# Four graph layers: relu of the normalised rows, casts, splits, biases and first turn moved to other engines

**Profile.** One profiled execution on the slowest core, in us unless ns is written; L12 is line 12 of the kernel. 1 busy time (PEld: TensorE's weight loads), 2 busy tenths in 40 slices (PEclk: granted clock), 3 DMA queues, 4 the chain that ended last, 5 costly groups with the idle time before them and its releaser, 6 DMA issues.

```text
span 1301.7 us, 39386 instructions
## 1 busy us (share of the span) xinstructions
PE 1163.3 (89%) x15385; PEld 966.6 (74%) x15385; DVE 1046.3 (80%) x2913; ACT 996.1 (77%) x2824; POOL 944.5 (73%) x1606
## 2 busy tenths in 40 slices
PE   3589999989999999999999999999999999999855
PEld 3367877777778777878777887778787788787743
DVE  3478888878888888888888888888888888888752
ACT  2367888788878878878887788778887888788652
POOL 1357777877877787778778777877787778777540
PEclk8689999999999999999999999999999999999996
DMA  5026656676766677766667666676566667665661
GB/s 179 9 50 107 118 114 119 138 123 120 128 131 131 119 135 131 127 120 137 130 110 131 134 129 131 122 132 130 120 134 131 131 120 134 131 130 111 119 115 48
DMA packets 508346, 156.52 MB, mean 120 GB/s; under 512 B 472064, under 2 KB 508160, under 8 KB 508160
## 3 DMA queue, kind: packets, MB, share of 16 engines
q1 hardware_dynamic: 508160, 154.00, 62.4%
HBM read 19.73 MB, written 16.78 MB: 28 GB/s over the span
## 4 chain that ended last, share of the span: by engine, by line
POOL 37%; DVE 24%; ACT 17%; PE 10%; DMA 8%; issue 4%; SPq 1%; POOLq 0%; DVEq 0%
DMA h_t<-h_rows 6%; ACT head_hi L1062 6%; POOL xn L1196 5%; POOL head_lo L1200 4%; POOL head_lo L1206 4%; POOL head_lo L1209 4%; POOL head_lo L1203 4%; DVE h_rows L889 3%; POOL rstd L1189 3%; ACT h_rows L1018 3%; DVE head_nmax L842 3%; DVE head_nmax L838 3%; DVE head_nmax L835 3%; POOL rstd L1220 3%; POOL xn L1193 3%
## 5 line engine op out<-in xcount | busy, mean ns | idle before, releaser
L385 PE MATMUL ps<-w_hi,h_t 128*128 128x256 f16 (+1 forms) x512 | 141.1, 276 | 7.8 <-DMA h_t<-h_rows 7.6
L386 PE MATMUL ps<-h_t,w_hi 128*128 128x256 f16 x512 | 140.9, 275 | 0.0
L387 PE MATMUL ps<-h_t,w_lo 128*128 128x256 f16 x512 | 140.8, 275 | 0.0
L385 PE MATMUL ps<-h_t,w_hi 128*128 128x256 f16 x512 | 140.8, 275 | 0.0
L386 PE MATMUL ps<-w_lo,h_t 128*128 128x256 f16 (+1 forms) x512 | 140.5, 274 | 0.0
L387 PE MATMUL ps<-w_hi,h_t 128*128 128x256 f16 (+1 forms) x512 | 140.2, 274 | 0.0
L385 PE MATMUL ps<-w_hi,agg_hi 128*128 128x256 f16 x512 | 140.1, 274 | 0.0
L386 PE MATMUL ps<-w_lo,agg_hi 128*128 128x256 f16 x512 | 139.7, 273 | 0.0
L387 PE MATMUL ps<-w_hi,agg_lo 128*128 128x256 f16 x512 | 139.4, 272 | 0.0
L1200 POOL TENSOR_TENSOR head_lo<-head_prob,head_hi 128x512 f16<-128x512 f32 x64 | 74.2, 1159 | 84.4 <-ACT head_hi L1062 84.4
L1062 ACT ACTIVATE head_hi<-head_prob 128x2048 f16<-128x2048 f32 x64 | 122.8, 1920 | 0.0
(11 more groups left out here) (192 smaller groups left out, 4956.2 us busy)
## 6 DMA issues: line engine op xcount, KB each, us to landing
x<-in_x SPq DMA_DIRECT2D x64, 256.0 KB, 3.1
out<-x SPq DMA_DIRECT2D x64, 256.0 KB, 2.7
h_t<-h_rows SPq DMA_TRANSPOSE x128, 3.1
head_t_hi<-head_hi SPq DMA_TRANSPOSE x64, 4.6
head_t_lo<-head_lo SPq DMA_TRANSPOSE x64, 4.3
mix_t<-mix_rows SPq DMA_TRANSPOSE x64, 3.0
w_f<-in_w SPq DMA_DIRECT2D x1, 256.0 KB, 2.8
w3t_f<-in_w_t SPq DMA_DIRECT2D x1, 256.0 KB, 3.1
```

What stands on the lines that cost most here:

```text
L385: pe.matmul(o, lh, rh, start=start, stop=False)
L386: pe.matmul(o, lh, rl, start=False, stop=False)
L387: return pe.matmul(o, ll, rh, start=False, stop=stop)
```

**Old kernel.**

| | before |
|---|---|
| time, median of 3 runs (lowest to highest) | 1293.63 us (1293.18 to 1296.23) |
| profiled execution, its span | 1303.47 us, 1301.7 us |
| TensorE busy, matmuls | 1163.3 us (89%), 15385 |
| VectorE busy | 1046.3 us (80%) |
| ScalarE busy | 996.1 us (77%) |
| GpSimd busy | 944.5 us (73%) |
| DMA packets, share of 16 engines | 508160, 62.4% |
| chain that ended last | POOL 37%, DVE 24%, ACT 17%, PE 10%, DMA 8% |

**Computes.**

```python
for L0..L3: h = max(layernorm(x), 0); x = x + layer(h)
# L0: one-head attention: h @ W (256 -> 128), masked leaky-relu logits,
#     softmax over neighbours, concat([alpha @ hW, hW])
# L1: deg * (h @ Wi.T + b) + adj @ (h @ Wj.T)
# L2: eight heads of 32: q, k, v = h @ W.T + b; softmax(mask(q k / sqrt(32))) @ v; @ Wo.T + bo
# L3: one-head attention as L0 with W (256 -> 256), attention @ Wh
```

**Patch.**

- Normalisation: before, GpSimd computed (x - mean) * rstd in two halves, and ScalarE took the relu with the cast (VectorE the remainder). Now ScalarE computes relu(rstd * x + shift) in two halves, and GpSimd casts the result and subtracts for the remainder. VectorE computes variance + eps and the shift.
- Layer 0: the rows go through a transposing DMA as two-byte parts, and the feature matmul is three two-byte products instead of one in four bytes.
- Heads: the exponentials are written back into their PSUM banks; the cast (now one per bank) and the remainder (VectorE instead of GpSimd) read them there. The normalised head mix also stays in PSUM until it is cast and split by halves.
- Biases of layers 1 and 2's output are added to x by GpSimd and no longer by matmuls.
- The setup of constants follows the first group's statistics, and adjacency loads are issued by ScalarE.
- PSUM banks are allotted anew and every engine's order of pieces is new.

```diff
-        t0_ps = ps[5]
-        f0_ps = ps[3]
-        r0_ps = ps[5]
-        p0_ps = ps[2]
-        s0_ps = ps[2]
-        ag0_ps = ps[3]
-        ag1_ps = ps[6]
-        m1_ps = ps[3]
-        q_ps = ps[4]
...
+        f0_ps = ps[5]
+        r0_ps = ps[4]
+        p0_ps = ps[3]
+        s0_ps = ps[6]
+        ag0_ps = ps[5]
+        ag1_ps = ps[7]
+        m1_ps = ps[7]
+        q_ps = ps[3]
+        k_ps = ps[7]
+        v_ps = ps[6]
+        sc0_ps = ps[0]
+        sc1_ps = ps[4]
+        sc2_ps = ps[1]
+        sc3_ps = ps[2]
+        sh0_ps = ps[5]
+        sh1_ps = ps[3]
+        pr_ps = ps[6]
+        f30_ps = ps[1]
+        f31_ps = ps[0]
+        r3_ps = ps[4]
...
+            def move0(g):
+                sp.wait_ge(rows_lo0_done, g + 1)
+                sp.dma_start(h0_t[g % 2][:, :, :], h0_rows[g % 2][:, :, :, :].rearrange("p h b d -> p (h b d)"), transpose=True).then_inc(move0_done[g % 2], 16)
...
+                if g >= 2:
+                    sp.wait_ge(make_value_done, g - 1)
...
-            def turn0_0(g):
-                pe.wait_ge(norm0_0_done, g + 1)
-                if g >= 3:
-                    pe.wait_ge(head_exp_2_done, g - 2)
-                turn(t0_ps, xn0[g % 2], 0)
-
-            def turn0_1(g):
-                pe.wait_ge(norm0_1_done, g + 1)
-                turn(t0_ps, xn0[g % 2], 1).then_inc(turn0_1_done, 1)
...
+                pe.wait_ge(move0_done[g % 2], 16 * (g // 2) + 16)
                 for b in range(GROUP):
                     for c in range(KC):
-                        last = pe.matmul(f0_ps[:, b * F0W:(b + 1) * F0W], h0t[g % 2][:, (c * GROUP + b) * P:(c * GROUP + b + 1) * P], w0_f[:, c, :],
-                                         start=(c == 0), stop=(c == KC - 1))
+                        last = triple(f0_ps[:, b * F0W:(b + 1) * F0W], h0_t[g % 2][:, b * KC + c, :], h0_t[g % 2][:, (GROUP + b) * KC + c, :], w0_hi[:, c, :], w0_lo[:, c, :],
+                                      start=(c == 0), stop=(c == KC - 1))
                 last.then_inc(feat0_done, 1)
...
-                pe.matmul(m1_ps[:, :].rearrange("p (b n) -> p b n", b=GROUP), deg_rows[:, :], b1_rows[:, :].unsqueeze(1).to_broadcast([P, GROUP, D]),
...
-                pe.matmul(pr_ps[:, :].rearrange("p (b n) -> p b n", b=GROUP), unit_rows[:, 0:P], out_rows[:, :].unsqueeze(1).to_broadcast([P, GROUP, D]),
-                          start=True, stop=False)
...
+            def setup():
+
+                link(dve.memset(unit_rows[:, :], 0.0))
...
+            def add_eps0(g):
+                dve.wait_ge(mean_var0_done, g + 1)
+                dve.tensor_scalar(vareps0[g % 2][:, :], moments0[g % 2][:, :, 1], EPS, None, ALU.add).then_inc(add_eps0_done, 1)
+
+            def shift0(g):
+                dve.wait_ge(power0_done, g + 1)
+                dve.scalar_tensor_tensor(nshift0[g % 2][:, :], moments0[g % 2][:, :, 0], -1.0, rstd0[g % 2][:, :], ALU.mult, ALU.mult).then_inc(shift0_done, 1)
+                if g == 0:
+                    setup()
...
-            def relu_lo1(g):
-                dve.wait_ge(relu_hi1_done, g + 1)
-                dve.scalar_tensor_tensor(h1_lo[g % 2][:, :, :], xn1[g % 2][:, :, :], 0.0, h1_hi[g % 2][:, :, :], ALU.max, ALU.subtract).then_inc(relu_lo1_done, 1)
...
+            def split_head_0(g):
+                dve.wait_ge(keep_head_0_done, g + 1)
+                dve.tensor_tensor(head_lo[g % 2][:, 0, :], sc0_ps[:, :], head_hi[g % 2][:, 0, :], ALU.subtract).then_inc(split_head_0_done, 1)
...
-            def split_out(g):
-                dve.wait_ge(keep_out_done, g + 1)
-                dve.tensor_tensor(mix_rows[g % 2][:, 1, :, :], heads[g % 2][:, :, :], mix_rows[g % 2][:, 0, :, :], ALU.subtract).then_inc(split_out_done, 1)
+            def split_out_0(g):
+                dve.wait_ge(keep_out_0_done, g + 1)
+                dve.tensor_tensor(mix_rows[g % 2][:, 1, 0, :].rearrange("p (h d) -> p h d", h=HEADS), sh0_ps[:, 0:HEADS * (DH + 1)].rearrange("p (h d) -> p h d", h=HEADS)[:, :, 0:DH], mix_rows[g % 2][:, 0, 0, :].rearrange("p (h d) -> p h d", h=HEADS), ALU.subtract).then_inc(split_out_0_done, 1)
...
+            def norm0_0(g):
+                act.activation(relu0[g % 2][:, 0, :], x[g % XBUF][:, 0, :], ACT.Relu, bias=nshift0[g % 2][:, 0:1], scale=rstd0[g % 2][:, 0:1]).then_inc(norm0_0_done, 1)
...
-                    last = act.activation(head_prob[:, 0, j * P:(j + 1) * P], sc0_ps[:, j * P:(j + 1) * P], ACT.Exp, bias=head_nmax[g % 2][:, 0, j:j + 1])
+                    last = act.activation(sc0_ps[:, j * P:(j + 1) * P], sc0_ps[:, j * P:(j + 1) * P], ACT.Exp, bias=head_nmax[g % 2][:, 0, j:j + 1])
...
-            def cast_heads(g):
-                act.wait_ge(head_exp_3_done, g + 1)
-                act.activation(head_hi[:, :, :], head_prob[:, :, :], ACT.Copy).then_inc(cast_heads_done, 1)
...
+            def keep_head_0(g):
+                act.wait_ge(head_exp_0_done, g + 1)
+                act.activation(head_hi[g % 2][:, 0, :], sc0_ps[:, :], ACT.Copy).then_inc(keep_head_0_done, 1)
...
+            def keep_out_0(g):
+                act.wait_ge(head_norm_0_done, g + 1)
+                act.activation(mix_rows[g % 2][:, 0, 0, :].rearrange("p (h d) -> p h d", h=HEADS), sh0_ps[:, 0:HEADS * (DH + 1)].rearrange("p (h d) -> p h d", h=HEADS)[:, :, 0:DH], ACT.Copy).then_inc(keep_out_0_done, 1)
...
-            def norm0_0(g):
-                pool.wait_ge(power0_done, g + 1)
-                pool.tensor_scalar(xn0[g % 2][:, 0, :], x[g % XBUF][:, 0, :], nmean0[g % 2][:, 0:1], rstd0[g % 2][:, 0:1], ALU.add, ALU.mult).then_inc(norm0_0_done, 1)
...
+            def rows_hi0(g):
+                pool.wait_ge(norm0_0_done, g + 1)
+                pool.tensor_scalar(h0_rows[g % 2][:, 0, :, :], relu0[g % 2][:, :, :], 1.0, 0.0, ALU.mult, ALU.add).then_inc(rows_hi0_done, 1)
+
+            def rows_lo0(g):
+                pool.wait_ge(rows_hi0_done, g + 1)
+                pool.tensor_tensor(h0_rows[g % 2][:, 1, :, :], relu0[g % 2][:, :, :], h0_rows[g % 2][:, 0, :, :], ALU.subtract).then_inc(rows_lo0_done, 1)
...
+            def add_deg_bias(g):
+                if g == 0:
+                    pool.wait_ge(bias_ready, 1)
+                pool.tensor_tensor(x[g % XBUF][:, :, :], x[g % XBUF][:, :, :], deg_b1[:, :].unsqueeze(1).to_broadcast([P, GROUP, D]), ALU.add).then_inc(add_deg_bias_done, 1)
...
-            def split_head_0(g):
-                pool.wait_ge(cast_heads_done, g + 1)
-                pool.tensor_tensor(head_lo[:, 0, :], head_prob[:, 0, :], head_hi[:, 0, :], ALU.subtract)
...
+            def add_out_bias(g):
+                if g == 0:
+                    pool.wait_ge(bias_ready, 2)
+                pool.tensor_tensor(x[g % XBUF][:, :, :], x[g % XBUF][:, :, :], out_bias[:, :].unsqueeze(1).to_broadcast([P, GROUP, D]), ALU.add)
```

More of the change, by code:

```diff
@@ L191, in build @@
         power0_done = sem("power0_done")
+        shift0_done = sem("shift0_done")
         norm0_0_done = sem("norm0_0_done")
-        norm0_1_done = sem("norm0_1_done")
-        turn0_1_done = sem("turn0_1_done")
-        relu_hi0_done = sem("relu_hi0_done")
+        rows_hi0_done = sem("rows_hi0_done")
+        rows_lo0_done = sem("rows_lo0_done")
+        move0_done = [sem(f"move0_done_{k}") for k in range(2)]
         feat0_done = sem("feat0_done")
@@ L308, in _ @@
             sp.dma_start(w0_f[:, :, 0:F0], rows(w0)).then_inc(w0_loaded, 16)
[L310 to L320, removed]
+            sp.dma_start(bqk[:, :], b_qk).then_inc(bias_loaded, 16)
             sp.dma_start(b1_row[:, :], b1.partition_broadcast(P)).then_inc(bias_loaded, 16)
             sp.dma_start(bo_row[:, :], b_o.partition_broadcast(P)).then_inc(bias_loaded, 16)
-            sp.dma_start(bqk[:, :], b_qk).then_inc(bias_loaded, 16)
+            sp.dma_start(bv_col[:, :], b_v).then_inc(w_loaded["o"], 16)
+            sp.dma_start(w_f[:, :, COL_WO:COL_WO + D], rows(w_o)).then_inc(w_loaded["o"], 16)
+            sp.dma_start(a3_f[:, :, :], rows(a3)).then_inc(w_loaded["3"], 16)
+            sp.dma_start(w3t_f[:, :, :], rows(w3_t)).then_inc(w_loaded["3"], 16)
+            sp.dma_start(w_f[:, :, COL_W3:COL_W3 + D], rows(w3)).then_inc(w_loaded["3"], 16)
             sp.dma_start(w_f[:, :, COL_WJ:COL_WJ + D], rows(w_j)).then_inc(w_loaded["j"], 16)
             sp.dma_start(w_f[:, :, COL_WI:COL_WI + D], rows(w_i)).then_inc(w_loaded["i"], 16)
+            load(1).then_inc(x_moved[1 % XBUF], 16)
             sp.dma_start(w_f[:, :, COL_WQ:COL_WQ + D], rows(w_q)).then_inc(w_loaded["q"], 16)
@@ L491, in message_0 @@
                         triple(m1_ps[:, 0 * D:1 * D], agg_hi[g % 2][:, 0, at], agg_lo[g % 2][:, 0, at], w_hi[:, c, col:col + D], w_lo[:, c, col:col + D],
-                                      start=False, stop=False)
+                                      start=(part == 0 and c == 0), stop=(part == 1 and c == KC - 1))
             def message_1(g):
@@ L501, in message_1 @@
```

(173 more changed lines are left out.)

525 lines of the change are left out of this document (225 added, 300 removed).

**Effect.** Faster: a run takes 4.0% less time than it did.

The kernel after takes 1241.61 us (median of 4 runs, 1239.11 to 1243.77) against 1293.41 us before on the same chip: a ratio of 0.9595 with a 95% interval of 0.9567 to 0.9622, 51.8 us less. The forecast was 17 us less.

A forecast was written before the change was run, and what follows sets the result against it. TensorE was taken to bound the kernel at 18.7 us a group; VectorE would take over at 17.7 us, 18.4 with 4% idle, so 64 groups save about 17 us: 1276 us, range 1235 to 1312.

The forecast's parts named there:

- TensorE binds: Steady stretch of the kernel before: TensorE, busy 17.6 of 18.7 us a group (94%), sets the time.
- with VectorE 2.6 us behind: Steady stretch before: VectorE, busy 16.1 us a group, comes next after TensorE.
- an idle share: Kernel after: 4% of VectorE idle, making its 17.7 us of work a group of 18.4 us.
- TensorE's relief: TensorE's busy time per group: net about -1.5 us, from 17.6 to 16.1.
- The first layer's exchange: TensorE per group: transposes (0.65 us) and four-byte feature matmuls (1.12) go, twelve two-byte matmuls (1.0) come in.
- The bound passes to VectorE: Steady stretch after: VectorE at 17.7 us a group becomes the limit, ahead of ScalarE 16.7 and TensorE 16.1.
- The mis-sized terms of the sum: VectorE's losses and gains per group, net +1.6 us to 17.7, giving 18.4 us with 4% idle.
- the eight tiny ones: Eight tiny instructions added to VectorE per group, put at 0.13 us each from the reciprocal's 0.155.
- the first layer's DMA turn: Kernel start: takes back the few us gained by moving the setup behind.
- VectorE keeps only 94%: Strongest slower case: VectorE, waiting on banks and hand-overs, stays 94% busy; 18.9 us a group, 1306 us; slower 0.28.
- The biases on GpSimd: Two bias additions on GpSimd per group, near 1.2 us, replacing TensorE's bias matmuls (0.39 and 0.38).
- the added DMA: DMA share of 0.67 rises by a seventh, with room left.

**Why the prediction was right in its direction and a third of its size.**

**Main cause.** The kernel before was not held by TensorE but by rings of hand-overs between queues that keep their written order. The commonest one, 18.48 us a turn in the chain, had 9.6 us of GpSimd steps, 4.2 of VectorE, 3.9 of ScalarE and no matmul; others, up to 19.1 us a turn, ran through transposing DMAs and a few matmuls. The change took GpSimd out of the repeating turn and made the turns by DMA rarer (8% of the chain before, 5% after). What is left is a ring of 17.93 us with 6.0 us of ScalarE and nearly all the rest VectorE. A group fell from 18.76 to about 18.0 us, 45 to 51 of the 64 us between the two profiled executions (the medians are 51.8 us apart). Halving GpSimd's head splits alone, in the kernel before, took 22 us (ratio 0.9823), so GpSimd's work did set part of the time. The rest, which needs the new pieces with their new order and their second buffers, is read from the two chains and was not isolated.

**"TensorE binds": wrong, and the step that failed.** The prediction read TensorE's 94% busy in the steady stretch as the bound, "with VectorE 2.6 us behind" (that is behind the 18.7 us of a group; behind TensorE's 17.6 us it is 1.5). Leaving both bias matmuls out of the kernel before moved it to 0.9972 of its time (3.5 us of the 49 that this reading wants). Putting them back into the kernel after left a group at 18.06 us against 18.05. The chain of the page before had pointed away from it: TensorE 10%, GpSimd 37%. The Trainium skill, in "Perfetto Trace Analysis", section "Identifying the Most-Contended Engine", says that the busy share of matmuls is no good measure of how close TensorE is to roofline, because pipelined instructions look smaller in the trace. The trace agrees in so far as 94% busy did not make TensorE the limit; how near it is to roofline no run here tests. With this wrong bound before, the saving was taken as a small step from one full engine to the next, and the hand-overs entered only as an idle share. What the runs showed in its place is the ring through GpSimd above.

**TensorE's relief was over-sized.** Forecast -1.5 us a group, measured 17.63 to 17.01, so -0.6. The two bias matmuls were put at 0.77 us from the busy time of their lines (24.8 and 24.4 us over 64 groups); without them TensorE's busy time fell by 0.33. The first layer's exchange was put at -0.77 too; with the biases back on TensorE, the kernel after was 0.29 us a group below the kernel before. Its twelve new matmuls of 130 columns were sized by others of 33 columns, at 0.08 us each; their three lines are busy for 0.19 us each. The lines, the two bias lines before and one of the three new ones after:

```profile
L585 PE MATMUL ps<-out_rows,unit_rows 128*128 128x512 f16 x64 | 24.8, 387 | 5.5 <-DMA mix_t<-mix_rows 5.4
L486 PE MATMUL ps<-b_rows,deg_rows 128*128 128x512 f16 x64 | 24.4, 382 | 0.0
```

```profile
L398 PE MATMUL ps<-w_lo,h_t 128*128 128x130 f16 x256 | 48.0, 222 | 0.0
```

Where matmuls of several lines overlap in the trace, the busy time of one line can't be subtracted from the engine's total. As TensorE did not bind, this cost nothing in time.

**"The bound passes to VectorE": right, but not to VectorE alone and not from TensorE.** VectorE is busy 17.45 of 18.05 us (96.7%) and holds 51% of the chain, ScalarE 31%. With 1.1 us a group of VectorE's head splits left out the kernel took 1219.5 us, 22 us less (26 by the ratios), so a group fell by 0.3 to 0.5 us only. Then the chain runs through ScalarE (34%) and TensorE (28%), with turns of 17.1 us. ScalarE was second in forecast and measurement, 16.7 and 17.23 us: a norm half, put near 0.4 us, took 0.59 to 0.77 us. GpSimd was put at 14.5 us (by the prediction's own terms, with 1.15 us a cast, the sum is 14.8) and measured 12.99, because its four casts took 0.62 us each.

**The mis-sized terms of the sum.** VectorE was put at 17.7 us with 4% idle, so 18.4 us a group; measured were 17.45 with 3.3% idle, 18.05. The 0.35 us are 22 us over 64 groups. A head split out of PSUM was charged its mean of 0.67 us, but in the chain such instructions begin 0.60 us after one another, since the end of one lies over the start of the next. Against it the eight tiny ones were cheaper and dearer at once: 0.07 to 0.08 us for variance + eps in the chain, 0.26 to 0.41 for three of the four shifts, against the 0.13 assumed. These two differences about cancel (0.28 us less, at least 0.26 us more), so the lines don't account for VectorE's 0.25 us. The other main term is the start and the end: no saving was forecast there, since the first layer's DMA turn would take back what the later setup gives. That holds up to the heads, whose first maxima start 1 us later than before, but of the 64 us between the profiled executions 14 to 19 lie in the start and the end together.

**"VectorE keeps only 94%": did not happen.** (17.7 us at 94% are 18.8 us a group, about 1300 us, and not the 18.9 and 1306 of the prediction.) The fear was that banks held longer by the heads, and two more hand-overs a norm, would leave VectorE waiting. In the kernel after the chain steps through 11 us of VectorE instructions in a row, with 0.2 us between them.

**The biases on GpSimd and the added DMA.** Each bias addition costs 1.27 us (forecast 1.2). The kernel with the biases back on TensorE is as fast (1239.35 us), so they are off the path. The DMA share rose from 0.68 to 0.76 as forecast, without a cost that the chain shows.

**What to carry to other kernels.**

When several queues are 80 to 95% busy, look in the chain of the steady stretch for a piece that comes back at the distance of one period, and add up the steps between its two appearances by engine; only those can shorten that ring. Expect the next ring close behind: in the kernel before, 2 us less GpSimd work a group gave 22 us, about 0.35 us a group, and a further 1 us less gave nothing more. Where two engines run nearly gapless in the ring, as VectorE and ScalarE after the change, less work on them is the first thing to try; 1.1 us a group less on VectorE gave 0.3 to 0.5 us there before matmuls took over the chain.

**What the runs showed of the hardware.**

GpSimd slowed down beside VectorE. The same norm half of 128x256 took 558 ns in six of its eight places in the kernel before, 829 and 1172 ns in the other two. Between 300 and 500 us, all 63 norm halves that overlap no VectorE instruction with two SBUF inputs last 0.56 us. Of the 21 that do overlap one, 18 last 0.89 to 1.60 us, and the other three, where the overlap begins late, 0.56. The timeline shows the dearest place starting just ahead of a VectorE subtraction of two SBUF tiles:

```profile
620.13 1.06 POOL L1196 TENSOR_SCALAR xn<-x,nmean,rstd 128x256 f32<-128x256 f32 x1
620.17 0.75 DVE L866 TENSOR_TENSOR mix_rows<-heads,mix_rows 128x512 f16<-128x512 f32 x1 [0.25 <-ACT mix_rows L1066]
```

In the kernel after, the relu remainders and the split of the mixed heads no longer read two SBUF tiles on VectorE, and GpSimd's four casts take 620 or 621 ns each, wherever they stand. The Trainium skill, "SBUF — State Buffer", section "SBUF: two separate sides", says that a VectorE instruction with two SBUF inputs and a GpSimd instruction that reads SBUF compete for one pair of ports, which the one that starts first holds for its whole instruction. This trace agrees in that GpSimd is slower beside such an instruction. It does not agree on the order: here GpSimd starts 0.04 us ahead and is still the one lengthened, from 0.56 to 1.06 us, while VectorE's 0.75 us is near its mean of 0.73. Times on GpSimd are rough in the profile, and that the port is the reason was not tested by itself. Half a microsecond of that sat in the ring of the kernel before.

Less work made a kernel slower: halving four of GpSimd's norm halves on top of its head splits moved the kernel before from 1274.5 to 1283.7 us (ratios 0.9823 and 0.9887, measured on different chips, with intervals of 0.9806 to 0.9840 and 0.9848 to 0.9926), and the chain moved to the DMA of the mixed heads, which takes from 3.3 to 5.3 us there. Why it varies stays open.
